# The causal mask inside VectorE's maximum passes, and other places for weight and mean pieces, in a two-layer transformer kernel

## The diff under test

The score matmuls by query are no longer followed by mask matmuls. In their place VectorE's maximum passes become `tensor_tensor_reduce`: each adds a bf16 tile `later` (zeros, then the triangle in the last 128 columns) to the scores in PSUM, writes the sum back and takes the maximum over the row. There are four passes per head instead of three and two small ones per four heads. The mask tile of the scores by key stays in `masks`. A weight piece has three places and its mean piece two; a weight place is loaded again when ScalarE's absolute sum of its piece is done, a mean place when GpSimd's subtraction is done. The tile `ones` shares memory with the first weight places and is set after the last piece.

```diff
-SLOTS = 2
+SLOTS = 3
+MEANS = 2
...
             def load_piece(i):
                 b, c = divmod(i, BESIDE)
+
+                def part(half):
+                    v = pairs[c * 3 // BESIDE][half].rearrange("p k n -> p (k n)").rearrange("p (c n) -> c p n", n=PIECE)
+                    return v[BESIDE // 3 * b + c % (BESIDE // 3)]
+
                 if i >= SLOTS:
                     sp.wait_ge(abs_done, i - SLOTS + 1)
-                for s in range(2):
-                    v = pairs[c * 3 // BESIDE][s].rearrange("p k n -> p (k n)").rearrange("p (c n) -> c p n", n=PIECE)
-                    sp.dma_start(wpiece[:, i % SLOTS, s, :], v[BESIDE // 3 * b + c % (BESIDE // 3)]).then_inc(
-                        piece_in[i % SLOTS], 16)
+                sp.dma_start(wpiece[:, i % SLOTS, :], part(0)).then_inc(piece_in[i % SLOTS], 16)
+                if i >= MEANS:
+                    sp.wait_ge(diff_done, i - MEANS + 1)
+                sp.dma_start(mean_of(i), part(1)).then_inc(mean_in[i % MEANS], 16)
...
-            def row_max(G, part, out, c0, n, k):
+            def row_max(G, part, i):
+                c = P * (i + 1)
+                region = ps[0][:, S_AT[i]:S_AT[i] + c]
                 dve.wait_ge(s_done, 3 * G + part + 1)
-                dve.tensor_reduce(out, ps[0][:, c0:c0 + n * k].rearrange("p (a k) -> p a k", k=k),
-                                  AX.X, ALU.max).then_inc(s_read, 1)
+                ins = dve.tensor_tensor_reduce(region, region, later[:, T - c:T], 1.0, LOWEST, ALU.add, ALU.max,
+                                               fm[:, G // QUAD % 2, G % QUAD, i:i + 1])
+                if i != 2:
+                    ins.then_inc(s_read, 1)
...
-                    row_max(s, 0, fm[:, Q % 2, h, 3:4], 0, 1, T)
+                    row_max(s, 0, 3)
...
-                    if h == 0 and Q >= 1:
-                        dve.wait_ge(fmax_done, 2 * Q)
-                    row_max(s, 1, bm[:, h, :], NB, 4, P)
-                    row_max(s, 2, fm[:, Q % 2, h, 1:2], 2 * NB, 1, 2 * P)
-                    if h == 3:
-                        dve.wait_ge(s_read, 3 * s + 3)
-                        dve.tensor_reduce(fm[:, Q % 2, :, 2], bm[:, :, 0:3], AX.X, ALU.max).then_inc(fmax_done, 1)
-                        dve.tensor_copy(fm[:, Q % 2, :, 0], bm[:, :, 3]).then_inc(fmax_done, 1)
+                    row_max(s, 1, 2)
+                    row_max(s, 1, 0)
+                    row_max(s, 2, 1)
...
                 if part == 0:
                     if G % QUAD == 0:
                         pe.wait_ge(stack_in[q % RING], 16 * len(Q_RUNS + K_RUNS) * (q // RING + 1))
-                    one(3, True)
-                    mask(384, P).then_inc(s_done, 1)
+                    one(3).then_inc(s_done, 1)
                 elif part == 1:
-                    one(2, True)
-                    one(0, False)
-                    mask(768, 2 * P).then_inc(s_done, 1)
+                    one(2, stop=False)
+                    one(0, start=False).then_inc(s_done, 1)
                 else:
                     if G % QUAD == 1 and G >= 5:
                         pe.wait_ge(max_neg, G // QUAD)
-                    one(1, True)
-                    mask(1152, P).then_inc(s_done, 1)
+                    one(1).then_inc(s_done, 1)
```

More of the change, by code:

```diff
@@ L39 @@
 EPS = 1e-5
+LOWEST = -3.0e38
 BESIDE = 21
 PIECE = 3 * KT * F // (BESIDE * B)
-SLOTS = 2
+SLOTS = 3
+MEANS = 2
 GT = 2
@@ L285, in attention_phase @@
         vaug = sb("vaug", 137216, [P, TT, H, D + 1])
-        ones = sb("ones", 145920, [P, P])
+        ones = sb("ones", 204800, [P, P])
         cosr = sb("cosr", 161792, [P, T])
@@ L292, in attention_phase @@
         sinr = sb("sinr", 202752, [P, T])
-        wpiece = sb("wpiece", 204800, [P, SLOTS, 2, PIECE])
-        mneg = sb("mneg", 208896, [3 * QUAD * TT, 2, P], BF16)
-        masks = sb("masks", 209408, [P, 2, 2 * P], BF16)
+        wpiece = sb("wpiece", 204800, [P, SLOTS, PIECE])
+        meanpiece = sb("meanpiece", 207872, [P, 1, PIECE])
+        meanpiece2 = sb("meanpiece2", 145920, [P, 1, PIECE])
+        mneg = sb("mneg", 146944, [3 * QUAD * TT, 2, P], BF16)
+        masks = sb("masks", 208896, [P, 2 * P], BF16)
+        later = sb("later", 209408, [P, T], BF16)
         identb = sb("identb", 210432, [P, P], BF16)
         fm = sb("fm", 210688, [P, 2, QUAD, TT])
-        bm = sb("bm", 210816, [P, QUAD, 4])
         mp = sb("mp", 210880, [P, 3, QUAD * TT], BF16)
@@ L305, in attention_phase, with mean_of @@
         following = pairs is None
+        def mean_of(i):
+            return (meanpiece, meanpiece2)[i % MEANS][:, 0, :]
         def planes(n, i=None):
@@ L347, in attention_phase @@
         v_copied = sem("v_copied")
-        s_done, s_read, fmax_done = sem("s_done"), sem("s_read"), sem("fmax_done")
+        s_done, s_read = sem("s_done"), sem("s_read")
         mp_step, mp_done, maxt_done, max_neg = sem("mp_step"), sem("mp_done"), sem("maxt_done"), sem("max_neg")
@@ L360, in attention_phase @@
         lo_stored = [sem(f"lo_stored{i}") for i in range(2)]
-        piece_in, diff_done, abs_done = (
-            [sem(f"piece_in{i}") for i in range(SLOTS)], sem("diff_done"), sem("abs_done"))
+        piece_in, mean_in, diff_done, abs_done = (
+            [sem(f"piece_in{i}") for i in range(SLOTS)], [sem(f"mean_in{i}") for i in range(MEANS)], sem("diff_done"), sem("abs_done"))
         if following:
@@ L470, in _ @@
             sp.dma_start(ident[:, :], ident_in).then_inc(const_in, 16)
-            sp.dma_start(at[:, :], mask_in).then_inc(const_in, 16)
+            sp.dma_start(at[:, :], mask_in[:, 0:T]).then_inc(const_in, 16)
+            sp.dma_start(un[:, 0:8, :].rearrange("p a b -> p (a b)"), mask_in[:, T:T + 2 * P]).then_inc(const_in, 16)
             if split_x:
@@ L567, in _ @@
             pool.memset(small[:, 4, :], -0.5).then_inc(ones_set, 1)
-            if pairs:
-                pool.memset(ones[:, :], 1.0).then_inc(ones_row, 1)
             def root(b):
@@ L602, in max_planes @@
                 f = fm[:, Q % 2, :, :].rearrange("p h i -> p (h i)")
-                pool.wait_ge(fmax_done, 2 * Q + 2)
                 pool.wait_ge(s_read, 3 * QUAD * (Q + 1))
@@ L676, in _ @@
                     i = piece_of[s]
-                    pool.wait_ge(piece_in[i % SLOTS], 32 * (i // SLOTS + 1))
-                    pool.tensor_tensor(wpiece[:, i % SLOTS, 0, :], wpiece[:, i % SLOTS, 0, :],
-                                       wpiece[:, i % SLOTS, 1, :], ALU.subtract).then_inc(diff_done, 1)
+                    pool.wait_ge(piece_in[i % SLOTS], 16 * (i // SLOTS + 1))
+                    pool.wait_ge(mean_in[i % MEANS], 16 * (i // MEANS + 1))
+                    pool.tensor_tensor(wpiece[:, i % SLOTS, :], wpiece[:, i % SLOTS, :], mean_of(i),
+                                       ALU.subtract).then_inc(diff_done, 1)
+                if pairs and s == 118:
+                    pool.wait_ge(abs_done, B * BESIDE)
+                    pool.memset(ones[:, :], 1.0).then_inc(ones_row, 1)
                 if pairs and s == 116:
@@ L816, in _ @@
                 if n == 2:
-                    act.wait_ge(const_in, 32)
+                    act.wait_ge(const_in, 48)
                     act.activation(identb[:, :], ident[:, :], ACT.Copy).then_inc(consts, 1)
-                    act.activation(flat(masks), at[:, :], ACT.Copy).then_inc(consts, 1)
+                    act.activation(later[:, :], at[:, :], ACT.Copy).then_inc(consts, 1)
+                    act.activation(masks[:, :], un[:, 0:8, :].rearrange("p a b -> p (a b)"), ACT.Copy).then_inc(consts, 1)
                 if split_x and 4 <= n < 4 + KT:
@@ L861, in _ @@
                     act.wait_ge(diff_done, i + 1)
-                    act.activation(wpiece[:, i % SLOTS, 0, :], wpiece[:, i % SLOTS, 0, :], ACT.Abs,
+                    act.activation(wpiece[:, i % SLOTS, :], wpiece[:, i % SLOTS, :], ACT.Abs,
                                    accum_out=sums[:, c * 3 // BESIDE, 7 * b + c % 7:7 * b + c % 7 + 1]).then_inc(abs_done, 1)
@@ L1023, in _ @@
                 if s < NH:
+                    if s == 0:
+                        dve.wait_ge(consts, 4)
                     if h == 0 and Q >= 2:
                         dve.wait_ge(mp_done, Q - 1)
-                    row_max(s, 0, fm[:, Q % 2, h, 3:4], 0, 1, T)
+                    row_max(s, 0, 3)
                 n = qk_at(s - 4)
@@ L1188, in scores, with one @@
                 q, c0 = G // QUAD, G % QUAD * T
-                def one(i, start):
+                def one(i, start=True, stop=True):
                     return pe.matmul(ps[0][:, S_AT[i]:S_AT[i] + P * (i + 1)],
@@ L1193, in one @@
                                      ks[0:ROWS, q % RING, c0:c0 + P * (i + 1)],
[L1194 to L1198, removed]
+                                     start=start, stop=stop, skip_group_check=True)
                 if G >= 1:
@@ L1241, in mask @@
                 def mask(a, n):
```

(6 more changed lines are left out.)

## The program it belongs to

```python
x = L0_attn_x                                       # (4, 512, 512) f32, 32 heads of 16 channels
x = layernorm(x + attention(x, wq, wk, wv, wo))     # layer 0, rotary, causal
x = layernorm(x + gated_ffn(x, W1, W2, W3))         # W = base + mean(|w - base|) * sign(w - base)
x = layernorm(x + attention(x, wq, wk, wv, wo))     # layer 1, rotary, causal
x = layernorm(x + x @ dequantised.T + bias)

def attention(x, wq, wk, wv, wo):
    ...
    scores = einsum('bqhd,bkhd->bhqk', q, k) * scale
    scores = where(causal, scores, -1e30)           # layer 1: -inf
    probs = softmax(scores)
    ...
```

## Where the time went without the edit

| | |
|---|---|
| time, median of 3 runs | 1735.1 us (1734.56 to 1735.75) |
| the profiled execution's own time | 1741.67 us |
| its span in the trace | 1739.9 us |
| PE busy | 1559.7 us (90%) |
| DVE busy | 973.2 us (56%) |
| POOL busy | 836.8 us (48%) |
| ACT busy | 727.1 us (42%) |

### One profiled run, no edit

One profiled execution on the slowest core, in us unless ns is written; L12 is line 12 of the kernel. 1 busy time (PEld: TensorE's weight loads), 2 busy tenths in 40 slices (PEclk: granted clock), 3 DMA queues, 4 the chain that ended last, 5 costly groups with the idle time before them and its releaser, 6 DMA issues. The chain is left out here.

```text
span 1739.9 us, 26244 instructions
## 1 busy us (share of the span) xinstructions
PE 1559.7 (90%) x9634; PEld 1052.3 (60%) x9634; DVE 973.2 (56%) x1752; ACT 727.1 (42%) x1298; POOL 836.8 (48%) x1070
## 2 busy tenths in 40 slices
PE   6779989989987789999999999867999999999796
PEld 4445555555554467878888888744565555555365
DVE  6556656657545648741141323476666766756547
ACT  4356646745644534421121122134654653654410
POOL 5236536635733458878177284341541531532233
PEclk9789999999998889999999999989999999999898
DMA  5454564564577454231040140255334444366531
GB/s 184 133 133 122 145 148 133 150 178 129 164 213 193 153 197 131 90 134 36 30 141 7 62 167 14 90 148 156 102 98 117 116 119 139 110 168 190 136 121 73
DMA packets 160399, 220.48 MB, mean 127 GB/s; under 512 B 16656, under 2 KB 122384, under 8 KB 156304
## 3 DMA queue, kind: packets, MB, share of 16 engines
q1 hardware_dynamic: 151312, 187.61, 38.0%
q0 software_dynamic: 5120, 29.36, 5.1%
q10 hardware_dynamic: 3840, 1.84, 0.4%
HBM read 151.91 MB, written 66.06 MB: 125 GB/s over the span
## 5 line engine op out<-in xcount | busy, mean ns | idle before, releaser
L925 DVE TENSOR_REDUCE m_a_fm<-banks 128x1 f32<-128x512 f32 (+1 forms) x512 | 279.1, 549 | 140.6 <-PE banks L1197 140.6
L1191 PE MATMUL banks<-m_a_ks,m_a_qs 96*128 96x512 bf16 (+3 forms) x1024 | 261.0, 312 | 43.2 <-DVE m_a_fm L925 26.8
L1236 PE MATMUL banks<-m_a_qs,m_a_ks 99*128 99x512 bf16 (+3 forms) x1024 | 238.4, 311 | 32.4 <-DMA m_a_qs<-m_a_mneg 27.7
L925 DVE TENSOR_REDUCE m_a_bm<-banks 128x4 f32<-128x512 f32 x256 | 175.5, 686 | 126.4 <-PE banks L1197 124.9
L784 ACT ACTIVATE m_a_pt<-banks 128x512 f32<-128x512 f32 x256 | 152.0, 594 | 193.1 <-PE banks L1242 191.7
L1236 PEld LDWEIGHTS banks<-m_a_qs,m_a_ks 99*128 99x128 bf16 x1024 | 91.9, 100 | 208.7 <-issue 102.5
L786 ACT ACTIVATE m_a_pt<-banks 128x768 f32<-128x768 f32 x256 | 207.2, 809 | 5.2 <-PE banks L1242 5.1
L1266 PE MATMUL banks<-m_a_pt,m_a_vaug 128*17 128x512 f32 (+3 forms) x2048 | 183.5, 455 | 4.1 <-ACT m_a_pt L786 2.2
L122 PE MATMUL banks<-m_x_hi,m_part 128*128 128x512 f32 x448 | 176.9, 395 | 7.0 <-DVE m_pl L1674 3.9
L1197 PE MATMUL banks<-m_a_masks,m_a_identb 128*128 128x128 bf16 (+1 forms) x768 | 175.7, 244 | 0.0
L124 PE MATMUL banks<-m_x_hi,m_part 128*128 128x512 f32 x448 | 175.4, 392 | 0.0
(11 more groups left out here) (245 smaller groups left out, 3273.1 us busy)
## 6 DMA issues: line engine op xcount, KB each, us to landing
m_a_qs<-q_planes SPq DMA_DIRECT2D x64, 192.0 KB
m_a_ks<-k_planes SPq DMA_DIRECT2D x64, 192.0 KB
x<-m_y SPq DMA_DIRECT2D x44, 256.0 KB, 2.9
m_a_wpiece<-in_w SPq DMA_DIRECT2D x84, 128.0 KB, 3.1
m_a_wpiece<-in_mean_w SPq DMA_DIRECT2D x84, 128.0 KB, 6.2
m_raw<-in_w SPq DMA_DIRECT2D x21, 512.0 KB, 7.7
m_raw<-in_mean_w SPq DMA_DIRECT2D x21, 512.0 KB, 7.2
q_planes<-m_pl SPq DMA_DIRECT2D x24, 384.0 KB, 2.8
```

The source lines that it names most:

```text
L925: dve.tensor_reduce(out, ps[0][:, c0:c0 + n * k].rearrange("p (a k) -> p a k", k=k), AX.X, ALU.max).then_inc(s_read, 1)
L1191: return pe.matmul(ps[0][:, S_AT[i]:S_AT[i] + P * (i + 1)], qs[0:ROWS, q % RING, c0 + i * P:c0 + (i + 1) * P], ks[0:ROWS, q % RING, c0:c0 ...
L1236: return pe.matmul(ps[1][:, ST_AT[j]:ST_AT[j] + T - P * j], ks[0:rows, q % RING, c0 + j * P:c0 + (j + 1) * P], qs[0:rows, q % RING, c0 + P ...
```

## On the chip

The edit saved 3.0% of the run time.

| | before | after |
|---|---|---|
| time, median | 1735.42 us (1734.56 to 1736.1, 4 runs) | 1682.11 us (1676.17 to 1686.54, 4 runs) |
| ratio after / before | | 0.970, 95% interval 0.9671 to 0.9729 |
| span of the profiled execution | 1739.9 us | 1684.7 us |
| PE / DVE busy | 1559.7 / 973.2 us | 1492.3 / 1023.9 us |

The kernel became 52 us faster by the ratio (0.030 x 1735), 53 by the medians. The one traced of the kernel before was long, 1741.67 us, so lengths taken off its own come out somewhat large.

What follows compares the result with a forecast made beforehand. TensorE was taken to set the pace in the attention layers' 256 head steps. Of 57 us of removed mask matmuls, 55% or 31 us was taken: 1735 - 31 = 1704 us, 8 in 10 between 1684 and 1732.

Steps and rivals of the forecast that it cites:

- the pieces: GpSimd's 180.3 us of waits for weight pieces delay the maxima it splits; earlier pieces were given at most 5 us.
- the mask's term: Attention layers, TensorE: removing three mask matmuls per head step was taken to bring 31 us, 55% of about 57.
- a bound of 57 us: TensorE, 256 head steps: 512 mask columns removed, 0.22 us per step, about 57 us as upper bound.
- The share: 55% of the 57 us arrives, as the maximum-GpSimd-transfer-TensorE chain and the exponentials get less room in shorter steps.
- The cost of the combined pass: VectorE: four passes adding the mask, at the plain maximum's rate, take 1.92 us against 1.78 for three.
- near 70%: VectorE's expected load in a shorter head step, if the combined pass runs at the plain maximum's rate.
- The feared case: VectorE: combined pass costs twice the plain maximum, some 1.9 us more per step, kernel near 1850 us; slower overall: 0.15.

## Afterwards

### Why the prediction was wrong

The forecast was 1704 us, between 1684 and 1732; measured were 1682.11, beyond the lower end. The direction was right; the pieces, which the sum left out as worth at most 5 us, were far too small in it, and the mask's term was too large.

The main cause of the gain is the pieces, not the mask. With the new places and releases alone, masks left on TensorE, the kernel took 1700.65 us: 30.7 us faster by its ratio of 0.9823. In the traces layer 0, which alone has pieces, lost 39.9 us and layer 1 lost 1.4. With the mask change alone the kernel took 1715.91 us, 15.6 us faster. By which of the two is put in first, the pieces bring 31 to 36 us and the mask 16 to 21.

The step that failed: "I give this at most 5 us", from GpSimd's 180.3 us of waits for pieces, which "hold up the maxima that it splits, but TensorE mostly has other work meanwhile". For that one path it was about right: in layer 0 TensorE's matmuls waited 4.6 us for the split maxima, and 5.0 with the new places. But it read one waiter of three. The same pieces held the sync engine's queue for 220.0 us, and that queue also carries the queries, keys, residuals and stores of the same layer; ScalarE waited 42.9 us for the subtractions. The place of a piece was loaded again only after the absolute sum two pieces back, so each piece's loop ran through the queue, the transfer, GpSimd and ScalarE, all of them in order. Freeing the mean place by its own reader is most of what opened it: with that one wait put back to the absolute sum, the changed kernel took 1707.49 us instead of 1682.11. Whether a third pair of places with the old release would do as well was not tried.

How the 30.7 us divide among the waiters is open; the queue has a part. With the new places alone TensorE's idle time in layer 0 fell from 73.4 to 51.6 us, most of all where matmuls wait for VectorE to empty their PSUM bank of the attention stage's output, which VectorE does only once stores that go through that queue are done (14.3 to 4.9 us). With the queue made to stand for the absolute sum again but the places kept, 17.5 of the 30.7 us went, though GpSimd's waits rose too, from 109.3 to 141.1 us. With GpSimd's subtraction left out, the new places still brought 22.2 us over the old ones. Taking only the subtraction away, with the old places, brought 18.9 us, which may be GpSimd's waits, its 61.5 us of work, or both.

Forecast for the mask: 55% of a bound of 57 us, 31 us. The bound was near: in layer 1, where only the mask acts, TensorE was busy 25.1 us less, 0.20 us a step where the forecast took 0.22. The share was over-sized: 15.6 us arrived with the mask alone and 21 on top of the places, 27 to 37%. In layer 1 TensorE also stood idle 13.8 us more, and the idle time before score matmuls that VectorE ended went from 31.7 to 49.2 us. On top of the new places the mask takes only 3.2 us more out of layer 0 in the profiled executions (512.4 to 509.2): TensorE's work fell by 21.4 us there, its idle time rose by 18.2, and GpSimd's waits for pieces rose from 109.3 to 130.8, so there the pieces seem still to set much of the pace.

The cost of the combined pass: taken at the plain maximum's rate, 1.92 us for four passes. Per column that was right (699 ns for 512 columns, 685 before), but every pass brings a read of its accumulator of 141 ns, mostly hidden under other passes, and the short ones are longer (465 ns for 256 columns, 413 before). VectorE's busy time rose by 0.2 us per step, to 72% of layer 1, where the forecast had it near 70%. The feared case, twice the plain cost, did not come.

The two errors pulled opposite ways, and that they cancelled in part is luck: 31 for the mask and nothing for the pieces stood in the sum, 16 to 21 and 31 to 36 were measured. The forecast missed by 22 us; with the mask's term right, it would have missed by 32 to 37.

### What to carry to other kernels

Before a wait is called harmless, look for everything that stands in order behind the same event: here one release held a transfer queue, GpSimd and ScalarE, and only GpSimd's waits were read. Free each buffer by its own last reader, above all where its reload passes through a queue that others need. Matmul time taken out is worth its full length only where TensorE's next work doesn't wait for what now does that work elsewhere; of 57 us, 16 to 21 arrived.

### What the runs showed of the hardware

Idle time of TensorE cost more than its length. In layer 0 the kernel before and the one with the new places alone run the same matmuls (3417 and 3416 records). TensorE's idle time fell from 73.4 to 51.6 us, 21.8 us; its busy time fell as well, from 478.9 to 460.8 us, with the mean granted clock up from 0.93 to 0.97 of 2.4 GHz (the granted clock is either 1.2 or 2.4 GHz, so fewer matmuls ran at the lower level). That is 18.1 of the 39.9 us. Over all seven traced kernels that run these matmuls, layer 0 shows the same. The two ends, the kernel with the new places and no subtraction of the means, and the one whose piece loads ScalarE issues (length, then TensorE's busy time; the clock is the third figure from the end):

```profile
40.20:544.20 504.00, 457.68 (x3417) 274.39 (x3418) 332.70 (x652) 299.98 (x616) 201.68 (x287) 0.97 0.64 171
40.60:674.40 633.80, 499.21 (x3417) 292.59 (x3418) 336.20 (x652) 304.18 (x616) 256.49 (x370) 0.89 0.52 136
```

Idle for 46.3 us, TensorE was busy for 457.7 at a clock of 0.97; idle for 134.6, for 499.2 at 0.89. The five between lie in the same order, but for two that differ by 0.2 us of idle time. So 88 us more of idle time came with 42 us more of busy time. That the waits lowered the clock is argued from these rows and was not tried by itself.
